# Order of steps in the feed-forward of a two-batch sandwich kernel: evictions before low halves, products of kept sums first in the last pair

**Profile.** How to read it: one execution, slowest core, us unless ns; L and a number is a source line. 1 busy time by engine, 2 the same in 40 slices (tenths; PEclk the granted TensorE clock), 3 DMA queues, 4 the chain that set the end, 5 groups by cost and what they waited for, 6 DMA issues and landing times. The chain is left out here.

```text
span 1673.2 us, 17345 instructions
## 1 busy us (share of the span) xinstructions
PE 1364.2 (82%) x6320; PEld 624.5 (37%) x6320; DVE 862.8 (52%) x1243; ACT 544.8 (33%) x528; POOL 758.1 (45%) x670
## 2 busy tenths in 40 slices
PE   4898884898998949676677998839889999769986
PEld 2353442443444414222224444414334443324332
DVE  5355655876565433433343346638766654534334
ACT  4313333433433222232232032423333343222222
POOL 4425544655565522333334055544555556323334
PEclk9999997999999979888888999969999999879998
DMA  8976541456677975653436866324556677685442
GB/s 188 219 215 219 162 142 42 111 156 162 189 183 192 228 189 156 165 139 101 112 90 114 200 222 214 114 90 117 153 161 176 183 198 179 172 193 121 114 126 88
DMA packets 385334, 263.30 MB, mean 157 GB/s; under 512 B 310977, under 2 KB 343489, under 8 KB 382945
## 3 DMA queue, kind: packets, MB, share of 16 engines
q1 hardware_dynamic: 366112, 237.81, 55.0%
q10 hardware_dynamic: 19136, 24.38, 4.5%
HBM read 127.40 MB, written 59.77 MB: 112 GB/s over the span
## 5 line engine op out<-in xcount | busy, mean ns | idle before, releaser
L537 PE MATMUL ring<-region,rings 128*128 128x512 f16 x1920 | 458.1, 400 | 143.7 <-DVE region L866 77.9
L537 PE MATMUL ring<-xh,rings 128*128 128x512 f16 x1536 | 353.2, 389 | 66.1 <-issue 43.7
L537 PE MATMUL ring<-region 128*128 128x512 f16 (+3 forms) x1920 | 369.2, 355 | 38.3 <-DMA region<-xh 27.8
L537 PEld LDWEIGHTS ring<-region,rings 128*128 128x128 f16 x1920 | 192.7, 102 | 406.1 <-DVE region L866 86.8
L537 PEld LDWEIGHTS ring<-region 128*128 128x128 f16 x1920 | 184.6, 101 | 218.4 <-issue 30.5
L537 PEld LDWEIGHTS ring<-xh,rings 128*128 128x128 f16 x1536 | 152.5, 100 | 251.3 <-issue 84.7
L805 DVE TENSOR_TENSOR rings<-temps,rings 128x1024 f16<-128x1024 f32 x80 | 157.2, 1965 | 130.5 <-ACT rings L1048 130.5
L1179 POOL TENSOR_SCALAR veps<-mv 128x1 f32<-128x1 f32 x128 | 37.6, 294 | 357.8 <-DVE mv L686 354.3
L537 PE MATMUL ring<-even,rings 128*128 128x512 f16 x768 | 174.0, 384 | 17.4 <-issue 17.4
L855 DVE TENSOR_TENSOR rings<-temps,rings 128x1024 f16<-128x1024 f32 x32 | 39.1, 1222 | 226.3 <-ACT rings L1094 226.3
L1048 ACT ACTIVATE rings<-temps 128x1024 f16<-128x1024 f32 x80 | 83.6, 1051 | 181.7 <-PE ring L537 110.9
(11 more groups left out here) (100 smaller groups left out, 1247.3 us busy)
## 6 DMA issues: line engine op xcount, KB each, us to landing
xio<-in_L_attn_x SPq DMA_DIRECT2D x48, 1024.0 KB, 5.8
xio<-in_L_attn_x SPq DMA_DIRECT2D x32, 512.0 KB, 4.6
x_rows<-xio SPq DMA_DIRECT2D x16, 1024.0 KB, 6.0
region<-x_rows SPq DMA_DIRECT2D x32, 512.0 KB, 4.5
out_x<-region SPq DMA_DIRECT2D x32, 512.0 KB, 5.4
energies<-xio SPq DMA_DIRECT2D x56, 256.0 KB, 3.8
rings<-in_L_ffn_weight SPq DMA_DIRECT2D x16, 512.0 KB, 6.2
weights<-rings SPq DMA_DIRECT2D x16, 512.0 KB, 6.3
```

Of the source, the lines that this page charges most:

```text
L537: mm = nc.tensor.matmul(ps, lhs[u], rhs[v], start=first and n == 0, stop=last and n == 2, skip_group_check=onto)
```

**Timings so far.**

| | before |
|---|---|
| time, median of 3 (lowest to highest) | 1679.07 us (1672.12 to 1682.58) |
| the profiled execution | 1675.02 us, span 1673.2 us |
| busy TensorE (PE) | 1364.2 us, 82% |
| busy VectorE (DVE) | 862.8 us, 52% |
| busy GpSimd (POOL) | 758.1 us, 45% |
| busy ScalarE (ACT) | 544.8 us, 33% |
| granted TensorE clock, mean | 0.927 |

**Computes.**

```python
def _layernorm(x, axis=-1, eps=1e-05):
    m = jnp.mean(x, axis=axis, keepdims=True)
    v = jnp.var(x, axis=axis, keepdims=True)
    return (x - m) / jnp.sqrt(v + eps)

# x is (2, 2048, 1024) f32
def attn(x, gamma):
    energy = jnp.einsum('bit,bjt->bij', x, x)
    energy_new = jnp.max(energy, axis=-1, keepdims=True) - energy
    attention = jax.nn.softmax(energy_new, axis=-1)
    return gamma * jnp.einsum('bij,bjt->bit', attention, x) + x

def ffn(x, weight, bias, lora_A, lora_B, starts):
    y = jnp.einsum('bsd,od->bso', x, weight) + bias
    ...  # adapter_idx and use_lora per batch from starts
    lo = jnp.einsum('bsr,bor->bso', jnp.einsum('bsd,brd->bsr', x, A), Bw) * LORA_SCALE
    return y + jnp.where(use_lora, lo, 0)

x = x + _layernorm(attn(_layernorm(x), gamma))
x = x + _layernorm(ffn(_layernorm(x), weight, bias, lora_A, lora_B, starts))
```

**Change tried.** In the last attention pair the products are taken in the order 6, 7, 1, 3, 4, 5, 2, each into a bank that it starts anew, and the results of 3 and 4 are each added in two places. In the feed-forward, the steps of each engine are ordered anew; VectorE, in step i, evicts and measures tile i-1 before it writes the low half of tile i+2; GpSimd makes the constants of row i+2 first and finishes tile i-2 in place of i-1. The loads of `wt[1]` and of the first rows stand in the last pair. ScalarE normalizes the first accumulator rows one step later. Some of the preparation of the last three rows of batch 1 follows the feed-forward.

```diff
--- before.py
+++ after.py
@@ -39,10 +39,11 @@
     COLUMN = [sum(NT - 4 * q for q in range(c)) for c in range(NT // 4 + 1)]
 
 
-    ORDER = [(5, 2, 3, 4, 6, 7, 1)] * (NP - 1) + [(3, 4, 6, 7, 1, 5, 2)]
-    BANK_OF = {5: 0, 2: 1, 3: 2, 6: 2, 4: 3, 7: 3, 1: 4}
+    ORDER = [(5, 2, 3, 4, 6, 7, 1)] * (NP - 1) + [(6, 7, 1, 3, 4, 5, 2)]
+    BANK_OF = [{5: 0, 2: 1, 3: 2, 6: 2, 4: 3, 7: 3, 1: 4}] * (NP - 1) + [{6: 0, 7: 1, 1: 2, 3: 3, 4: 4, 5: 0, 2: 1}]
     INTO = {5: ((0, 0, -1), (0, 1, 1)), 2: ((1, 0, 1), (1, 1, -1)), 3: ((0, 1, 1),), 6: ((1, 1, 1),),
             4: ((1, 0, -1),), 7: ((0, 0, -1),), 1: ((0, 0, 1), (1, 1, 1))}
+    INTO = [INTO] * (NP - 1) + [{**INTO, 3: ((0, 1, 1), (1, 1, 1)), 4: ((1, 0, -1), (0, 0, -1))}]
     LEFT = {5: ((0, 0), ALU.add, (0, 1)), 2: ((1, 0), ALU.add, (1, 1)), 6: ((1, 0), ALU.subtract, (0, 0)),
             7: ((1, 1), ALU.subtract, (0, 1)), 1: ((0, 0), ALU.add, (1, 1)), 3: ((0, 0), None, None), 4: ((1, 1), None, None)}
 
@@ -54,7 +55,7 @@
     products = []
     for b in range(NB):
         products += [(("E", b, e), e % 5) for e in range(NE)]
-        products += [(("A", b, m, k), BANK_OF[k]) for m in range(NP) for k in ORDER[m]]
+        products += [(("A", b, m, k), BANK_OF[m][k]) for m in range(NP) for k in ORDER[m]]
         for i in range(NT):
             products += [(("F", b, i, c), (2 * i + n) % 5) for n, c in enumerate((1, 0) if i == NT - 1 else (0, 1))]
     number = {key: n for n, (key, _) in enumerate(products)}
@@ -116,7 +117,7 @@
               region[:, 8 * KIB:16 * KIB].rearrange("p (w s n) -> p w s n", w=4, s=2 * NK)]
         x2 = temps[:, :].rearrange("p (s d) -> p s d", s=2)
         y = region[:, 20 * KIB:24 * KIB].bitcast(F32).rearrange("p (s d) -> p s d", s=2)
-        xf = [region[:, (16 + 2 * q + (4 if q > 1 else 0)) * KIB:(18 + 2 * q + (4 if q > 1 else 0)) * KIB].bitcast(F32) for q in (2, 3, 4, 5, 0, 1)]
+        xf = [region[:, (16 + 2 * q + (4 if q > 1 else 0)) * KIB:(18 + 2 * q + (4 if q > 1 else 0)) * KIB].bitcast(F32) for q in range(6)]
 
         left = rings[:, 0:6 * KIB].rearrange("p (g n v d) -> p g n v d", g=3, n=NP, v=2)
         left_flat = rings[:, 0:6 * KIB].rearrange("p (g f) -> p g f", g=3)
@@ -312,11 +313,11 @@
                     sp.wait_ge(xt_dma[t % 4], DMA * (f // 4))
                 wait_low_x(sp, f)
                 if b and t < 4:
-                    sp.wait_ge(pr_done, number["A", b - 1, NP - 1, 2] + 1)
+                    sp.wait_ge(pr_done, number["A", b - 1, NP - 1, ORDER[NP - 1][2]] + 1)
                 elif b and t < 8:
                     sp.wait_ge(pr_done, number["F", b - 1, NT - 1, 1] + 1)
                 elif b and t < 10:
-                    sp.wait_ge(out_done, NT * b - 4)
+                    sp.wait_ge(out_done, NT * b - 2)
                 elif b and t < 12:
                     sp.wait_ge(out_dma[t % 2], DMA * NP * b)
                 elif b:
@@ -410,14 +411,14 @@
                 if w == 0:
                     free_strip(b, NP - 2)
                 elif w == 4:
-                    sp.wait_ge(pr_done, number["A", b, NP - 1, 1] + 1)
+                    sp.wait_ge(pr_done, number["A", b, NP - 1, ORDER[NP - 1][2]] + 1)
                 sp.dma_start_transpose(wt[w // 4][:, w % 4, :, :], wd[b, w]).then_inc(wt_dma[w // 4], DMA)
 
             def load_xf(b, i):
                 if i >= 6:
                     sp.wait_ge(out_done, b * NT + i - 5)
-                elif i >= 4:
-                    sp.wait_ge(pr_done, number["A", b, NP - 1, 1] + 1)
+                elif i < 2:
+                    sp.wait_ge(pr_done, number["A", b, NP - 1, ORDER[NP - 1][2]] + 1)
                 else:
                     free_strip(b, NP - 1)
                 sp.wait_ge(x1_dma, DMA * (b * NP + i // 2 + 1))
@@ -475,6 +476,9 @@
                 for m in range(NP):
                     for s in range(7):
                         h = b * LB + 7 * m + s
+                        if m == NP - 1 and s == 3:
+                            load_xf(b, 0)
+                            load_xf(b, 1)
                         if s < 5 or m < NP - 1:
                             turn_left(h + 2, m + (s >= 5))
                         else:
@@ -493,11 +497,11 @@
                                 load_wt(b, s + 2)
                             if s == 2:
                                 load_bias(b)
-                            if s in (4, 5):
-                                load_xf(b, 2 * s - 8)
-                                load_xf(b, 2 * s - 7)
-                for w in range(4, NK):
-                    load_wt(b, w)
+                            if s >= 3:
+                                load_wt(b, s + 1)
+                            if s == 4:
+                                load_xf(b, 2)
+                                load_xf(b, 3)
                 for i in range(NT):
                     if i == 2:
                         store_x1(b, NP - 1)
@@ -511,13 +515,13 @@
                         if i == 0:
                             load_x(b + 1, 0)
                             load_x(b + 1, 1)
-                        if i == 3:
+                        if i == 2:
                             load_x(b + 1, 2)
                             load_x(b + 1, 3)
-                        if 3 <= i < NT - 1:
-                            load_x(b + 1, i + 1)
-                        if 3 <= i < 7:
-                            turn_x(b + 1, i - 3)
+                        if i >= 4:
+                            load_x(b + 1, i)
+                        if 4 <= i < 8:
+                            turn_x(b + 1, i - 4)
             store_out(LAST, NT - 2)
             store_out(LAST, NT - 1)
             for s in range(2):
@@ -621,12 +625,13 @@
             def attend(b, m, k):
                 h = left_att(b, m, k)
                 ps = begin(("A", b, m, k))
+                onto = k in (6, 7) and m < NP - 1
                 pe.wait_ge(lt_dma[h % 3], DMA * (h // 3 + 1))
                 for n in range(NP):
                     if m == 0 and k in RIGHT_STEP:
                         pe.wait_ge(rl_done, 3 * (b * NP + n) + RIGHT_STEP[k])
                     lhs = [left_t[:, h % 3, 2 * n + u, :] if n <= m else left[:, h % 3, n, u, :] for u in range(2)]
-                    mm = product(ps, lhs, right_of(k, n), n == 0 and k not in (6, 7), n == NP - 1, k in (6, 7))
+                    mm = product(ps, lhs, right_of(k, n), n == 0 and not onto, n == NP - 1, onto)
                 mm.then_inc(pr_done, 1)
 
             def feed_forward(b, i, c):
@@ -830,7 +835,7 @@
                 dve.wait_ge(acc_done, b * NT + 2 * m + 2)
                 dve.wait_ge(coef_done, b * NP + m + 1)
                 dve.wait_ge(ev_done, number[key])
-                for r, h, sign in INTO[k]:
+                for r, h, sign in INTO[m][k]:
                     place = acc[:, m % 2, r, h * BANK:(h + 1) * BANK]
                     c = coef[:, m % 2, 0 if sign > 0 else 1, r:r + 1]
                     ins = nc.vector.scalar_tensor_tensor(place, bank(key), c, place, ALU.mult, ALU.add)
@@ -875,13 +880,14 @@
             stats_x(0, 0)
             stats_x(0, 1)
             for b in range(NB):
+                if b:
+                    stats_x(b, 15)
+                    low_x(b, 14)
...
@@ -922,17 +928,19 @@
                         h = b * LB + 7 * m + s
                         if s == 0 and m:
                             add_product(b, m - 1, 6)
+                        if s == 1:
+                            coefficients(b, m)
+                        if s:
+                            add_product(b, m, s - 1)
                         if s < 5 or m < NP - 1:
                             low_left(h + 2)
+                        else:
+                            low_ffn(b, s - 5)
                         if s == 0:
                             if m == 0:
                                 right_low(b, NP - 1)
                             if m + 1 < NP:
                                 column_minima(b, m + 1)
-                        if s == 1:
-                            coefficients(b, m)
-                        if s:
-                            add_product(b, m, s - 1)
                         if s == 1 and m:
                             stats_att(b, m - 1)
                         if s == (2 if m else 3) and m + 1 < NP:
@@ -942,29 +950,27 @@
                         if m == NP - 1:
                             if s == 3:
                                 scale_bias(b)
-                            if s == 5:
+                            if s == 4:
                                 stats_xf(b, 0)
                                 stats_xf(b, 1)
-                                low_ffn(b, 0)
                             if s == 6:
                                 stats_xf(b, 2)
-                                low_ffn(b, 1)
                 for i in range(NT):
-                    if i == 0:
+                    if i:
+                        measure_y(b, i - 1)
+                    else:
```

(70 more changed lines are left out.)

**Estimate beforehand.** TensorE was taken to bound most stages, a loop of waits the feed-forward of batch 0. Gains 84 + 15 + 30 = 129, less 5 and 15, gave 109 us off 1679: 1570 us, between 1540 and 1615.

**Outcome.** The edit saved 11.2% of the run time.

| | before | after |
|---|---|---|
| time, median (lowest to highest) | 1679.62 us (1672.12 to 1682.58) | 1489.97 us (1489.54 to 1493.14) |
| ratio, 95% interval | | 0.8883 (0.8856 to 0.8911) |
| the profiled execution's span | 1673.2 us | 1488.0 us |
| granted TensorE clock, mean | 0.927 | 0.962 |

What follows compares the result with a forecast made beforehand.

Steps and rivals of the forecast that it cites:

- Three moves were to open the loop: Feed-forward: eviction and statistics before the next low half, next row's constants before the last sum, that sum a step later.
- The loop of waits sets the pace, not the work of any engine: Feed-forward of batch 0: four engines wait in turn; TensorE busy 102.59 of 154 us, no other engine above 61.34.
- 84 us to gain in batch 0 and 15 in batch 1: Feed-forward: 249.7 us for 31 products against 166 dense, up to 84 back; batch 1 takes 181.3 us, 15 to gain.
- the dense pace: Feed-forward: a dense product was taken as 5.34 us, so 31 take 166 us.
- 30 us from the earlier loads: Last pair: the second weight half's load overlaps it, shrinking weight waits and idle before the first product; 15 us per batch.
- The two weight waits: Start of each feed-forward: waits of 16.16 and 16.61 us were to shrink through the earlier load of the second weight half.
- Less 20 us for tiles that are not quite dense and for later rows at the change of batch: Subtracted from the gain: 15 us for feed-forward tiles not quite dense, 5 for later rows at the change of batch.
- The forecast's way to the other side: New queue loop through final sum, store, eviction; DMA delays last pair's left tiles by the weights' gain: 1685 us; slower 0.03.

**Why the prediction failed in size.**

The kernel was forecast faster, at 1570 us (1540 to 1615), and took 1489.97 us against 1679.62, a ratio of 0.8883 (0.8856 to 0.8911). The direction held, and the feed-forward stages gave most of the gain, as forecast; the sum was 109 us, and 185 us show between the two spans. The 76 us between them are, to 0.4 us, 43 us in the attention stages, which had no term (35 of them a stall behind ScalarE), 20 us subtracted for losses that did not come, and 19.5 us by which the gain in the feed-forward was counted too small, less 6 us of the gain from the earlier loads.

**The main cause.** In the feed-forward, VectorE's and GpSimd's lists of steps together closed a loop of waits. GpSimd made the next row's constants only behind the final sum of a finished tile, and that sum waited for ScalarE; ScalarE needed the constants for the high half of the next tile; VectorE had the low half of that tile ahead of the next eviction; and TensorE waited for the bank that the eviction empties. In batch 0 the rows prepared for batch 1 lay in the same loop, on all three engines. So from the sixth tile of batch 0 on a tile took some 19 us for 10.4 us of products (18.6 in the turn of the loop that was read row by row). With the old lists of both, and SyncE's with them, put back into the new kernel it took 1598.59 us, 115 us more by the ratios, and the two feed-forward stages took 260.0 and 181.3 us, as before the change (260.2 and 181.3), against 160.6 and 162.4. SyncE's part was not run alone; in that kernel the other four engines waited only 9.6 us for DMAs in the stage of batch 0. One list alone does not do it: with VectorE's put back the kernel took 1518.03 us, with GpSimd's 1497.78 us. In batch 1, where no next rows are prepared, either new list suffices (160.7 us in both runs).

**Three moves were to open the loop: eviction ahead of the low half, the next row's constants ahead of the final sum, that sum a step later. The second is borne out, the first is not needed, the third is none.** Read as one endless list, GpSimd's final sum still follows the constants of y of the same tile; what moved is the next row's constants, from behind the sum to ahead of it, and the work on a row of batch 1, from ahead of the sum to behind it. With the eviction alone moved back behind the low half the kernel took 1479.27 us, ratio 0.8871 (0.8842 to 0.8901), no slower than the whole change. That move opens the loop only where GpSimd keeps its old list: in batch 1 the stage then takes 160.7 us with it and 181.3 without.

**The loop of waits sets the pace, not the work of any engine: right.** With the loop gone, in the feed-forward of batch 0, no engine is at its limit but TensorE: 160.64 us busy of 161, GpSimd 108.17, VectorE 104.62. The Trainium skill, page PSUM — Partial Sum Buffer, section Engine vs sequencer instructions, says that the queues of ScalarE, VectorE and GpSimd are strict FIFO (first in, first out). The trace agrees: with the old lists put back, VectorE's eviction ran only behind a low half that had waited 11.52 us for ScalarE, though its product had ended over 4 us before.

**84 us to gain in batch 0 and 15 in batch 1: right in kind, too small.** They were 99.6 and 18.9 us. In batch 0 the idle time of 10.51 us at the end of the stage, ahead of the energies of batch 1, was taken as fixed; it belonged to the same waits and went. And the dense pace was taken as the 5.34 us of one product, where products start every 5.18 us: 5 us over 31 products. In the old stage TensorE waited 75.8 us for evictions of y; of the other 24 us of the 99.6 some 22 were matmuls at the lower clock after each wait, 24 of them in up to 7.97 us in place of 5.34. The Trainium skill, page TensorE: Matmul & The Clock Gate, section What's actually happening, has an idle array at 1.2 GHz and a busy one at 2.4 GHz. The runs agree: the clock was 0.82 in part of that stage and 0.84 with the old lists put back, and 1.00 without the waits.

**30 us from the earlier loads: 23.8 measured, for another reason.** This step had the wrong mechanism. The forecast gave the gain to the loads of the second weight half, now inside the last pair. With these four loads put back behind the pair the kernel took 1484.8 us, ratio 0.8907 (0.8879 to 0.8936), not told apart from the whole change; from the start of the last pair to the second feed-forward product it was 60.8 us with and without them in batch 0, against 71.8 before. The two weight waits fell to 2.15 and 2.69 us as forecast, but in this stretch of crowded queues other waits took their place: in batch 0 the first feed-forward product waited 6.57 us for an eviction that stood behind the statistics of a row loaded late, and 1.35 us without the early weight loads. What seems to have paid is that the rows of the first feed-forward tiles come earlier, so that SyncE waited 5.6 us in place of 18.0 ahead of their turns; with the four weight loads put back behind the pair those loads started 45.9 us into it, against 57.2 before the change. This is read from the traces, and no run took it apart.

**Less 20 us for tiles that are not quite dense and for later rows at the change of batch: wrong.** Both terms came out near 0. In batch 0 the products start every 5.18 us to the end. The energies of batch 1 follow the last product without a gap, and from their first product to the first of attention it is 198.8 us, against 198.5.

**The step left out: ScalarE's accumulator rows, 35 of the 43 us that the attention stages gained.** This is the largest miss. The diff moves that step, and the forecast had no term for it, as if the attention stages stayed as they were. Before, ScalarE waited 15.93 us for the first accumulator rows with the normalization of the last right rows behind them, and TensorE was idle for 21.79 and 21.88 us in the two batches. Moving that one step, alone, in the kernel before made it 1634.11 us from 1667.96, a ratio of 0.9787 (0.9755 to 0.9819), 35.5 us; in the whole change the two stalls fell to 3.61 and 4.64 us, 35.4 us less. The other 8 us of the attention stages stay open. The profile's view of waits listed 61.1 us of TensorE's idle time as "issue" in four pieces, the longest 21.9 us; two of these were this stall.

The forecast's way to the other side had two parts. A new loop through the later final sum, its store and the next eviction did not appear: VectorE waited 2.0 us in all for a store in batch 0. That the crowded DMA engines hold back the last pair by what the weights gain came true: moving the four weight loads into the pair changed nothing that the runs can tell.

**What to carry to other kernels.**

Where every engine has idle time and TensorE waits at a fixed rhythm, write down one turn of the loop from the timeline, and look in each engine's list for a step that waits for a slow partner ahead of a step that another engine needs. Changing one list may leave a shorter loop or none: here two lists had to be as they were to lose the whole gain. Write each list as an endless one before comparing: a step that moves from the end of a round to the start of the next has not moved. Look up every step that a diff moves in the trace of before, also one that seems a detail; a single wait at the head of ScalarE's list cost nearly a fifth of the whole gain. A load that is moved earlier in a full queue can move the wait to its neighbours.

**What the runs showed of the hardware.**

In the crowded last pair of the kernel after, one transposing DMA held SyncE's queue for 1.8 to 6.6 us. SyncE in the last pair of the kernel after (start, duration, instruction):

```profile
560.85 6.58 SPq L386 DMA_TRANSPOSE rings<-rings  x1
567.49 2.39 SPq L415 DMA_TRANSPOSE region<-weights  x1
...
573.66 4.92 SPq L415 DMA_TRANSPOSE region<-weights  x1
...
579.74 4.76 SPq L386 DMA_TRANSPOSE rings<-rings  x1
```

The DMA share is 1.03 in the stretch from 518 to 597 us. At a DMA share of 0.53, from 640 to 760 us in the kernel with the lists of three engines put back, a turn of a left tile of the same size took 1.32 to 2.00 us. The two turns ahead of the first attention pair took 1.18 us each, but they move an eighth of that size. Whether the queue or the DMA engines set the 60 us of this stretch stays open.
